# The first block of the passes and the split of the matrices, moved into attention's last steps, in a one-core hybrid layer

## The chip, the core and the metric

The kernel runs on one core of one Trainium2 chip. The metric is the device time of one execution, in microseconds (us). The core has five engines that run their own instruction streams and wait for each other on semaphores: TensorE (PE in the profile; its weight loads are PEld), VectorE (DVE), ScalarE (ACT), GpSimd (POOL) and SyncE (SP), which here only issues DMA transfers.

## The reference

Four layers, each added to x of shape (4, 2048, 256), each on a layer norm of x: causal attention with 16 heads of 16, a feed-forward layer, a layer that mixes each row with a decayed sum of the rows before it, and the same feed-forward layer again.

```
x = x + attn_a(layernorm(x))   # softmax(mask(q k^T) / 4) v, then @ W_o + b_o
x = x + ffn(layernorm(x))      # h = butterfly(x @ W_exp + b_exp); gelu(h + up_bias)
                               # then butterfly, @ W_con + b_con, + down_bias
x = x + attn_b(layernorm(x))   # sigmoid(r_in @ Wr^T) * (v_in @ Wv^T @ Wo^T)
x = x + ffn(layernorm(x))
```

A butterfly is ten linear stages, so the kernel multiplies it into the matrix beside it: one "up" matrix of 256 x 1024 before the gelu and one "down" matrix of 1024 x 256 behind it.

## The kernel before

Four phases follow each other: `consts_phase` builds the up and down matrices, `project_phase` makes q, k and v, `attention_phase` does the softmax and the product with v, and `block_passes` does all that is row-wise behind it. Each phase is a block of five streams, one per engine, and ends in a barrier of all five: no engine enters the next phase before every stream of this one has run out.

**Attention.** It runs over 16 units (a batch and four of its heads), each of 68 steps (`Steps`, a fixed table). In a step TensorE makes two banks of scores (line 1025), ScalarE takes their exponential (L1001) into `prob`, GpSimd zeroes what the causal mask forbids in tiles on the diagonal (L910), and some four steps later TensorE multiplies with v (L1081, `p_out`). VectorE meanwhile takes row maxima for scores to come, 46 steps ahead (L953). So in the last unit it has nothing more to reduce from step 22 on; TensorE then fills the place of those products with two products a step whose result nobody reads (`keep_warm`, L1104). Behind a group of 512 rows ScalarE copies the sum out (`o_t`, L1007), SP stores it to DRAM (`ctx`, L874) and spreads the softmax sums over the partitions (L877), VectorE inverts them (L985) and SP stores the inverse (`inv`, L881).

From step 24 of the last unit SP also fetches what the passes need (`fetch_for_passes`): `load_sums(t)` (L1716, `num`, four transfers) and `load_inverse(t)` (L1724, `inv_rows`, four transfers) are the unnormalised context and the inverse sums of block t; then W_o, the up and down matrices in four pieces, and the first eight blocks of x.

**The passes.** The rows are 16 blocks of 512, gone through twice (pass one: attention's W_o, residual, first feed-forward; pass two: the rest). What a block of pass one needs, in order: `normalise(t)` on GpSimd (num times inv_rows, L1732) and `add_bias(t)` (x plus b_o, L1738); `copy_a` on ScalarE and `low_half_of_context` on VectorE, which split the context into a rounded part and the remainder (L1455, L1356); `layer_product` on TensorE (L1562, `d_w`, 24 products with W_o); `front` on VectorE: residual (L1381), statistics (L1302, L1307), and, after `inverse_std` on GpSimd (L1274, L1276), the normalised rows (L1314); `turns_b` on TensorE (L1534), and the split of the turned rows (L1468 on ScalarE, L1363 on VectorE); `up` (L1580, `d_h`, 48 products into two banks in turn, with the gelu L1487 on ScalarE between: group m of six waits for gelu m-2), the split of the hidden rows (L1491, L1368), and `down` (L1592, `d_y`, 96 products). TensorE runs ahead: in the body of block t it does `up(t)`, `layer_product(t+1)`, 72 products of `down(t)`, `turns_b(t+1)`, and the last 24.

GpSimd's order in that body is fixed too: normalise and add_bias of block t+1, then `inverse_std` for block t, then `x_bias` (L1294). So `inverse_std(1, 1)` stands behind `normalise(2)` and `add_bias(2)`. SP issues for block 2 first the second half of x (eight blocks, L1242) and then its num and inv_rows.

Before the first body stands a prologue that splits W_o (L1499, L1423), the matrices (L1496, L1349), and takes block 0 through all steps up to the split of its turned rows:

```
            act.wait_ge(k.wo_loaded, 16)
            act.activation(wo_half[0][:], k.wo_raw, ACT.Copy).then_inc(wo_high, 1)
            copy_a(True, 0, 0)
            high_half_of_matrices()
            copy_b(True, 0, 0)
```

## Time and profile before

| | us |
|---|---|
| median of 3 runs | 2734.65 (2733.38 to 2737.73) |
| the profiled execution | 2735.26 |
| its span, first to last instruction | 2733.5 |
| TensorE busy | 2556.5 (94%) |
| VectorE busy | 2095.2 (77%) |
| ScalarE busy | 1703.6 (62%) |
| GpSimd busy | 561.7 (21%) |

The profiled execution lies 0.61 us above the median, and its span is 1.8 us shorter than its time. Busy time is an average over phases that have different limits, so a stage is read from the instructions in order of time (the timeline), where each row gives its start, its duration, engine and line, the tiles, the number of instructions merged into it, and in brackets how long the engine had been idle and what ended that. The granted clock is the share of TensorE's full clock of 2.4 GHz; 0.5 is its lower level, 1.2 GHz. In the 40 slices of the page TensorE stands at nine tenths or more nearly throughout; the two slices from 1708 to 1845 us, where attention ends and the passes begin, show 7.

### The profile page before, as it was taken

The page shows a single profiled execution, that of the slowest core. Times are in us where ns is not written, and L with a number is a line of the kernel's source. Part 1 is how long each engine was busy: PE and PEld are TensorE (multiplying, and loading weights), DVE is VectorE, ACT ScalarE, POOL GpSimd, SP SyncE. Part 2 cuts the span into 40 slices and gives each one's busy share as a digit, 9 for nine tenths or more (in the row PEclk, how much of TensorE's full clock was granted, in tenths as well). Part 3 has the DMA queues.
Part 4 walks back from the last instruction along what each step waited for, and adds up shares of the span by engine and source line. Part 5 has one row for each costly group of instructions (what it writes and reads, how often), then busy time and mean ns, then how long its engine had stood idle before and what let it go on. Part 6 is the DMA issues. An engine that isn't in the chain of part 4 may idle for free. (4 is left out here: it accounts for less than half of the span.)

```text
span 2733.5 us, 49596 instructions
## 1 busy us (share of the span) xinstructions
PE 2556.5 (94%) x18484; PEld 1597.0 (58%) x18484; DVE 2095.2 (77%) x3086; ACT 1703.6 (62%) x3167; POOL 561.7 (21%) x1208
## 2 busy tenths in 40 slices
PE   3998899999999999999999999779999999999999
PEld 2885333343344333434443343369999998888888
DVE  7667999999999999999999997054555567777774
ACT  4442577777777777777777777634443444555444
POOL 1110121122111211121211121143334221111111
PEclk7897799999999999999999999989999999999999
DMA  6693330333033303330332030320111000000000
GB/s 135 236 308 132 56 60 11 64 60 60 10 64 60 60 11 64 60 58 13 64 60 54 17 65 31 119 106 34 47 37 42 16 1 17 23 16 17 16 16 24
DMA packets 116444, 160.39 MB, mean 59 GB/s; under 512 B 42155, under 2 KB 75694, under 8 KB 110062
## 3 DMA queue, kind: packets, MB, share of 16 engines
q1 hardware_dynamic: 102750, 152.73, 22.7%
q10 hardware_dynamic: 13456, 4.50, 0.8%
q8 instruction: 148, 2.42, 0.4%
q14 instruction: 90, 0.74, 0.1%
HBM read 94.14 MB, written 61.34 MB: 57 GB/s over the span
## 5 line engine op out<-in xcount | busy, mean ns | idle before, releaser
L1001 ACT ACTIVATE prob<-p_score 128x512 f32<-128x512 f32 x2176 | 1132.6, 606 | 365.6 <-PE p_score L1025 365.2
L953 DVE TENSOR_REDUCE part_max<-p_peak 128x2 f32<-128x1024 f32 x896 | 1060.7, 1215 | 81.0 <-PE p_peak L1058 74.7
L1025 PE MATMUL p_score<-q_op,k_op 50*128 50x512 f32 (+3 forms) x2560 | 868.3, 417 | 58.9 <-DVE part_max L953 16.6
L1058 PE MATMUL p_peak<-k_op,q_op 48*128 48x512 f32 (+3 forms) x2560 | 873.7, 437 | 13.0 <-DVE part_max L953 10.3
L1025 PEld LDWEIGHTS p_score<-q_op,k_op 50*128 50x128 f32 x2560 | 405.8, 186 | 582.9 <-DVE part_max L953 322.1
L1081 PE MATMUL p_out<-prob,v_op 128*32 128x512 f32 (+3 forms) x5120 | 587.3, 540 | 0.0
L1058 PEld LDWEIGHTS p_peak<-k_op,q_op 48*128 48x128 f32 x2560 | 402.4, 190 | 28.8 <-DVE part_max L953 24.1
L1592 PE MATMUL d_y<-down_half,d_hidden 128*128 128x256 f32 x3072 | 381.9, 284 | 2.6 <-DVE d_hidden L1368 2.6
L1580 PE MATMUL d_h<-d_x_t,up_half 128*128 128x512 f32 x1536 | 370.2, 398 | 11.7 <-DVE d_x_t L1363 5.9
L1592 PEld LDWEIGHTS d_y<-down_half,d_hidden 128*128 128x128 f32 x3072 | 371.0, 190 | 4.0 <-DVE d_hidden L1368 3.1
L1580 PEld LDWEIGHTS d_h<-d_x_t,up_half 128*128 128x128 f32 x1536 | 285.6, 188 | 84.8 <-ACT d_gelu L1487 12.3
L910 POOL TENSOR_SCALAR_AFFINE_SELECT prob<-prob 128x256 f32<-128x256 f32 (+1 forms) x448 | 189.9, 439 | 529.9 <-ACT prob L1001 529.9
L1468 ACT ACTIVATE d_x_t<-d_turn 128x512 fp32r<-128x512 f32 x64 | 34.8, 596 | 368.7 <-PE d_turn L1534 368.7
L1368 DVE TENSOR_TENSOR d_hidden<-d_gelu,d_hidden 128x512 fp32r<-128x512 f32 x256 | 170.4, 686 | 105.0 <-ACT d_hidden L1491 105.0
L1487 ACT ACTIVATE d_gelu<-d_h,hidden_bias 128x512 f32<-128x512 f32 x256 | 174.5, 688 | 95.3 <-PE d_h L1580 95.1
L1081 PEld LDWEIGHTS p_out<-prob,v_op 128*32 128x32 f32 x5120 | 107.5, 108 | 159.4 <-issue 78.6
L956 DVE TENSOR_REDUCE part_max<-p_peak 128x8 f32<-128x1024 f32 x128 | 153.2, 1219 | 28.3 <-PE p_peak L1058 28.0
L1491 ACT ACTIVATE d_hidden<-d_gelu 128x512 fp32r<-128x512 f32 x256 | 156.1, 622 | 0.0
L928 POOL TENSOR_SCALAR big<-neg_max 128x16 f32<-128x16 f32 x64 | 16.2, 253 | 667.6 <-DVE neg_max L970 667.6
L1274 POOL TENSOR_SCALAR d_var_eps<-d_mean_var 128x4 f32<-128x4 f32 x48 | 15.3, 319 | 621.1 <-DVE d_mean_var L1307 621.1
L1049 PEld LDWEIGHTS p_peak<-above,pick 64*128 64x128 bf16 x1280 | 37.6, 95 | 152.7 <-DVE part_max L953 113.6
L1049 PE MATMUL p_peak<-above,pick 64*128 64x256 bf16 (+1 forms) x1280 | 115.1, 258 | 6.0 <-DVE part_max L953 2.2
(125 smaller groups left out, 2202.6 us busy)
## 6 DMA issues: line engine op xcount, KB each, us to landing
q_op<-q_parts SPq DMA_DIRECT2D x96, 256.0 KB, 7.5
k_op<-k_parts SPq DMA_DIRECT2D x96, 256.0 KB, 7.6
q_parts<-a_parts SPq DMA_DIRECT2D x32, 512.0 KB, 3.8
k_parts<-a_parts SPq DMA_DIRECT2D x32, 512.0 KB, 5.6
ctx<-o_t SPq DMA_DIRECT2D x64, 256.0 KB, 2.5
...
```

The lines of the kernel that those rows point to most:

```text
L910: ins = pool.affine_select(out=part, in_=part, compare_op=ALU.is_ge, fill=0.0, base=0, pattern=[[0, part.shape[1]], [1, P]], channel_multi ...
L953: dve.tensor_reduce(part_max[:, g, 2 * p:2 * p + 2, at], tile, AX.X, ALU.max)\
L956: dve.tensor_reduce(part_max[:, g, 2 * p:2 * p + 2, SLOTS - 1:SLOTS + 3], tile.rearrange("p b (x w) -> p b x w", w=P), AX.X, ALU.max)\
L1001: act.activation(prob[:, i % ST.PBUF, par, :], p_s[:, ST.place(z, s, par)], ACT.Exp, scale=SCALE)\
L1025: return pe.matmul(out[:, at:at + n], k_op[z][half(par, ROWS), p, kb * P:(kb + 1) * P], q_op[z][half(par, ROWS), p, q0:q0 + n], start=True ...
L1058: return pe.matmul(bank[:, at:at + n], q_op[y][half(par, PROD), p, q0:q0 + P], k_op[y][half(par, PROD), p, key:key + n], start=start, stop ...
L1081: return pe.matmul(p_o[32 * h:32 * h + 2 * HD, q0:q0 + n], v_op[y][:, kb, h, :], prob[:, slot, h % 2, at:at + n], start=start, stop=stop, ...
L1368: dve.tensor_tensor(hidden[1][:, m], gelu[:, m % RAW], hidden[0][:, m], ALU.subtract)\
L1487: act.activation(gelu[:, m % RAW], p_h[:, m % 2], ACT.Gelu, bias=k.hidden_bias[:, m:m + 1]).then_inc(gelu_done, 1)
L1491: act.activation(hidden[0][:, m - 1], gelu[:, (m - 1) % RAW], ACT.Copy).then_inc(h_high, 1)
L1580: ins = pe.matmul(p_h[:, m % 2], k.up_half[l][:, c, m * P:(m + 1) * P], x_t[r][:, c], start=(c == 0 and l + r == 0), stop=(c == CT - 1 and ...
L1592: ins = pe.matmul(p_y[:, a], hidden[l][:, m, a * P:(a + 1) * P], k.down_half[r][:, m], start=(m == 0 and l + r == 0), stop=(m == HT - 1 an ...
```

## The change

Block 0 of pass one, up to the split of its turned rows, and the splits of W_o and of the four pieces of the matrices are done in the last unit of attention, from step 28 on. The rounded copies that ScalarE made are made by VectorE (`tensor_copy`). TensorE does block 0's 24 products in steps 38 to 41 and its 8 transposes in steps 52 and 53, in the banks of `p_peak`; the products nobody reads move to its other two banks from step 51. GpSimd does `normalise(0)` and `add_bias(0)` ahead of the masks of steps 34 to 38 and `inverse_std` ahead of those of steps 63 to 67. The prologue of the passes is gone. The inverse of the very last group of attention is taken inside block 0 of the passes instead of at attention's end, and SP's waits for the stored context move to block 12. The second half of x is loaded two blocks at a time behind the loads of blocks 2 to 5. Some tiles and PSUM banks are placed elsewhere and shared by both phases.

```diff
+        assert sb.at <= k.map.first_block
+        p_o = ps("p_out", [P, BLK])
         p_s = ps("p_score", [P, ST.RING, BLK])
         p_m = ps("p_peak", [P, 4, BLK])
-        p_o = ps("p_out", [P, BLK])
+        p_turn = p_m[:, 0:2]
+        p_w = p_m[:, 2:4].rearrange("p b (t n) -> p (b t) n", n=D)
...
+        LAST_GROUP = (UNITS - 1, G - 1)
+        FETCH = 24
+        FIRST_TURN = 52
...
                     k.load_sums(sp, 0)
                     k.load_inverse(sp, 0)
                 elif i == 1:
+                    sp.dma_start(k.wo_raw, w.W_o.rearrange("(t p) n -> p t n", p=P)).then_inc(k.wo_loaded, 16)
+                elif i == 2:
+                    sp.dma_start(k.x_all[:, 0], k.x_tiles[0]).then_inc(k.x_zero, 16)
+                elif i < 7:
+                    dram, raw = k.pieces[i - 3][:2]
+                    sp.dma_start(raw, dram).then_inc(k.weights_loaded[i - 3], 16)
+                elif i == 7:
                     k.load_sums(sp, 1)
-                    sp.dma_start(k.wo_raw, w.W_o.rearrange("(t p) n -> p t n", p=P)).then_inc(k.wo_loaded, 16)
-                elif i < 6:
-                    dram, raw = k.pieces[i - 2][:2]
-                    sp.dma_start(raw, dram).then_inc(k.weights_loaded[i - 2], 16)
                 else:
-                    sp.dma_start(k.x_all[:, i - 6], k.x_tiles[i - 6]).then_inc(k.x_first, 16)
+                    sp.dma_start(k.x_all[:, i - 7], k.x_tiles[i - 7]).then_inc(k.x_first, 16)
+                if i == 14:
+                    wait(sp, k.scaled, 1)
+                    k.load_inverse(sp, 1)
...
+                    if (v, g) == LAST_GROUP:
+                        continue
...
+                if u == UNITS - 1 and FETCH <= s < FETCH + 7 + NBLK // 2:
+                    fetch_for_passes(s - FETCH)
             units(sp, step)
-            wait(sp, k.scaled, 1)
-            k.load_inverse(sp, 1)
-            for i in range(2):
-                sp.wait_ge(ctx_stored[i], 16 * G // 2 * UNITS)
-                sp.wait_ge(inv_stored[i], 16 * G // 2 * UNITS)
...
+            def first_block(s):
+                if s == FETCH + 4:
+                    k.normalise(pool, 0)
+                elif s == FETCH + 8:
+                    k.add_bias(pool, 0)
+                elif s == 46:
+                    k.inverse_std(pool, 1, 0)
...
 
         @block.vector
...
+            def first_block(s):
+
+                if s == FETCH + 9:
+                    wait(dve, k.wo_loaded, 16)
+                    wait(dve, peak_ready, N * UNITS)
+                    dve.tensor_copy(k.wo_half[0][:], k.wo_raw).then_inc(k.wo_high, 1)
+                    wait(dve, k.wo_high, 1)
+                    dve.tensor_tensor(k.wo_half[1][:], k.wo_raw, k.wo_half[0][:], ALU.subtract).then_inc(k.wo_low, 1)
+                elif s == FETCH + 10:
+                    wait(dve, k.scaled, 1)
+                    dve.tensor_copy(k.first_context[0][:], k.num[:, 0]).then_inc(k.copied_a, 1)
+                    wait(dve, k.copied_a, 1)
+                    dve.tensor_tensor(k.first_context[1][:], k.num[:, 0], k.first_context[0][:], ALU.subtract)\
+                        .then_inc(k.low_a, 1)
+                elif s in (FETCH + 12, FETCH + 14, FETCH + 16, FETCH + 18):
+                    i = (s - FETCH - 12) // 2
+                    _, raw, high, low = k.pieces[i]
...
+                    dve.tensor_copy(high, raw).then_inc(k.weights_high, 1)
+                    wait(dve, k.weights_high, i + 1)
+                    dve.tensor_tensor(low, raw, high, ALU.subtract).then_inc(k.weights_low, 1)
+                elif s == 44:
+                    wait(dve, k.w_ready, 1)
+                    wait(dve, k.biased, 1)
+                    for a in range(2):
...
+                    ins.then_inc(k.w_read, 1)
+                    wait(dve, k.w_read, 1)
...
+                elif s == 48:
+                    wait(dve, k.rstd_done[1], 1)
...
+                elif s == FIRST_TURN + 2:
+                    wait(dve, k.turn_b, 1)
+                    for c in range(CT):
+                        dve.tensor_copy(k.x_t[0][:, c], p_turn[:, c]).then_inc(k.copied_b, 1)
+                        wait(dve, k.copied_b, c + 1)
+                        dve.tensor_tensor(k.x_t[1][:, c], p_turn[:, c], k.x_t[0][:, c], ALU.subtract)\
+                            .then_inc(k.low_b, 1)
...
+                    if (v, g) == LAST_GROUP:
+                        continue
...
+                if u == UNITS - 1:
+                    first_block(s)
...
+            def keep_warm(s, par):
+                pe.matmul(p_m[:, par + (2 if s > FIRST_TURN - 2 else 0)], q_op[1][half(par, PROD), 0, 0:P], k_op[1][half(par, PROD), 0, 0:BLK],
                           start=True, stop=True, skip_group_check=True)
+
+            def first_block(s):
+                if 38 <= s < 38 + TT:
+                    a = s - 38
+                    if a == 0:
+                        wait(pe, k.wo_low, 1)
+                        wait(pe, k.low_a, 1)
+                    for c in range(CT):
+                        for l, r in HALVES:
+                            ins = pe.matmul(p_w[:, a], k.first_context[l][:, c, a * P:(a + 1) * P], k.wo_half[r][:, c],
+                                            start=(c == 0 and l + r == 0), stop=(c == CT - 1 and l == 1))
+                    if a == TT - 1:
+                        ins.then_inc(k.w_ready, 1)
+                elif s == FIRST_TURN - 2:
+                    wait(pe, k.w_read, 1)
+                elif FIRST_TURN <= s < FIRST_TURN + CT:
+                    c = s - FIRST_TURN
+                    wait(pe, k.xn_done[1], 1)
+                    for a in range(TT):
+                        ins = pe.transpose(p_turn[:, c, a * P:(a + 1) * P], k.first_xn[:, a, c * P:(c + 1) * P],
+                                           k.ident[:])
+                    if c == CT - 1:
+                        ins.then_inc(k.turn_b, 1)
...
-                if t == 2:
-
-                    wait(sp, weights_low, 4)
-                    wait(sp, wo_low, 1)
-                    for i in range(NBLK // 2, NBLK):
-                        sp.dma_start(resident(i), k.x_tiles[i]).then_inc(k.x_second, 16)
+                if t == 12:
+                    for i in range(2):
+                        sp.wait_ge(k.ctx_stored[i], 16 * GROUPS // 2 * UNITS)
+                        sp.wait_ge(k.inv_stored[i], 16 * GROUPS // 2 * UNITS)
                 if t > 1:
                     wait(sp, low_a, t - 1)
                     k.load_sums(sp, t)
                     wait(sp, scaled, t)
                     k.load_inverse(sp, t)
+                if t == 2:
+                    wait(sp, k.inv_ready, GROUPS * UNITS)
+                    apart(sp)
+                    sp.dma_start(k.inv[UNITS - 1, GROUPS - 1], k.inv_sums[:, (GROUPS - 1) % 2])\
+                        .then_inc(k.inv_stored[(GROUPS - 1) % 2], 16)
+
+                    wait(sp, weights_low, 4)
+                    wait(sp, wo_low, 1)
+                if 2 <= t < 6:
+                    for i in range(NBLK // 2 + 2 * t - 4, NBLK // 2 + 2 * t - 2):
+                        sp.dma_start(resident(i), k.x_tiles[i]).then_inc(k.x_second, 16)
...
-            def low_half_of_matrices():
-                for i, (_, raw, high, low) in enumerate(k.pieces):
-                    wait(dve, weights_high, i + 1)
-                    dve.tensor_tensor(low, raw, high, ALU.subtract).then_inc(weights_low, 1)
+            def last_inverse():
+
+                z = (GROUPS - 1) % 2
+                wait(dve, k.sums_spread[z], 16 * (GROUPS // 2) * UNITS)
+                wait(dve, k.inv_stored[z], 16 * ((GROUPS // 2) * UNITS - 1))
+                dve.reciprocal(k.inv_sums[:, z], k.sums[:, z]).then_inc(k.inv_ready, 1)
...
-            dve.wait_ge(wo_high, 1)
-            dve.tensor_tensor(wo_half[1][:], k.wo_raw, wo_half[0][:], ALU.subtract).then_inc(wo_low, 1)
-            low_half_of_context(0, 0)
-            front(True, 0, 0)
-            low_half_of_matrices()
-            low_half_of_turned(True, 0, 0)
...
+                    if along(first, b, j) == 0 and m == 1:
+                        last_inverse()
...
-            def high_half_of_matrices():
-                for i, (_, raw, high, _) in enumerate(k.pieces):
-                    wait(act, k.weights_loaded[i], 16)
-                    act.activation(high, raw, ACT.Copy).then_inc(weights_high, 1)
-
-            act.wait_ge(k.wo_loaded, 16)
-            act.activation(wo_half[0][:], k.wo_raw, ACT.Copy).then_inc(wo_high, 1)
-            copy_a(True, 0, 0)
-            high_half_of_matrices()
-            copy_b(True, 0, 0)
...
-                    if t == 0:
-                        wait(pe, wo_low, 1)
...
-            layer_product(True, 0, 0)
-            turns_b(True, 0, 0)
...
-        if t % (NBLK // 2) == 0:
-            pool.wait_ge(k.x_second if t else k.x_first, 16 * NBLK // 2)
+        if t == 0:
+            pool.wait_ge(k.x_zero, 16)
+        elif t == 1:
+            pool.wait_ge(k.x_first, 16 * (NBLK // 2 - 1))
+        elif t == NBLK // 2:
+            pool.wait_ge(k.x_second, 16 * NBLK // 2)
```

The order of the instructions shows where this puts them. First SP's queue in the last unit of attention, where the loads for the passes are issued (`num` and `inv_rows`: context and inverse sums of a block; `q_op`: the shift of the scores; `x_all`: the home of x, where W_o and the matrices are parked until split). Before:

```order
L1724 DMA inv_rows<-inv 64x1x512 x4
L867 DMA q_op_52<-shift_turned 2x4x128 [waits b_turn_done]
L867 DMA q_op_52<-shift_turned 2x4x128 x3
L1716 DMA num<-ctx 64x1x512 x4
L843 DMA x_all<-in_L_attn_a_W_o 128x2x256
L846 DMA x_all<-up_matrix_dram 128x1024 x2
L846 DMA x_all<-down_matrix_dram 128x1024 x2
L848 DMA x_all<-in_L_attn_a_x 128x4x256 x3
L881 DMA inv<-inv_sums 128x16 [waits b_inv_ready]
```

and now:

```order
L1811 DMA inv_rows<-inv 64x1x512 x4
L874 DMA q_op_52<-shift_turned 2x4x128 [waits b_turn_done]
L874 DMA q_op_52<-shift_turned 2x4x128 x3
L843 DMA x_all<-in_L_attn_a_W_o 128x2x256
L845 DMA x_all<-in_L_attn_a_x 128x4x256
L848 DMA x_all<-up_matrix_dram 128x1024 x2
L848 DMA x_all<-down_matrix_dram 128x1024 x2
L1803 DMA num<-ctx 64x1x512 x4
L852 DMA x_all<-in_L_attn_a_x 128x4x256
L890 DMA inv<-inv_sums 128x16 [waits b_inv_ready]
L852 DMA x_all<-in_L_attn_a_x 128x4x256 x6
L1811 DMA inv_rows<-inv 64x1x512 [waits scaled]
```

W_o now stands directly behind the shift, block 0 of x and the matrices follow it, and the second pair's `num` has moved behind them, with its `inv_rows` issued once `normalise(0)` is done.

Next, SP's queue at the barrier and at the start of the passes. Before:

```order
L877 DMA sums<-o_t 128x1x16 [waits b_inv_ready]
L881 DMA inv<-inv_sums 128x16 [waits b_inv_ready]
L1724 DMA inv_rows<-inv 64x1x512 [waits scaled]
L1724 DMA inv_rows<-inv 64x1x512 x3
L764 UNCONDITIONAL_BRANCH [waits b_ctx_stored1,b_inv_stored1,b_inv_stored0,b_ctx_stored0]
L1233 UNCONDITIONAL_BRANCH [waits barrier_Pool_Activation_PE_DVE_SP_release]
L1242 DMA x_all<-in_L_attn_a_x 128x4x256 [waits d_wo_low,d_weights_low]
L1242 DMA x_all<-in_L_attn_a_x 128x4x256 x7
L1716 DMA num<-ctx 64x1x512 [waits d_low_a]
L1716 DMA num<-ctx 64x1x512 x3
```

and now:

```order
L884 DMA sums<-o_t 128x1x16 [waits b_inv_ready]
L764 UNCONDITIONAL_BRANCH
L1321 UNCONDITIONAL_BRANCH [waits barrier_Pool_Activation_PE_DVE_SP_release]
L1803 DMA num<-ctx 64x1x512 [waits d_low_a]
L1803 DMA num<-ctx 64x1x512 x3
L1811 DMA inv_rows<-inv 64x1x512 [waits scaled]
L1811 DMA inv_rows<-inv 64x1x512 x3
L1337 DMA inv<-inv_sums 128x16 [waits b_inv_ready]
L1344 DMA x_all<-in_L_attn_a_x 128x4x256 [waits d_wo_low,d_weights_low]
L1344 DMA x_all<-in_L_attn_a_x 128x4x256
```

No load and no wait for a stored result stands ahead of the barrier any more, and block 2's `num` and `inv_rows` are issued ahead of two blocks of x instead of behind eight.

Last, GpSimd's queue around `normalise(0)` (`AFFINE_SELECT` on `prob` is the mask). Before:

```order
L910 AFFINE_SELECT prob<-prob 128x2x128 [waits b_prob_ready]
L910 AFFINE_SELECT prob<-prob 128x2x128
L910 AFFINE_SELECT prob<-prob 128x4x128 [waits b_prob_ready]
L1732 TENSOR_TENSOR num<-num,inv_rows 128x1024 [waits sums_loaded0,inverse_loaded]
L1738 TENSOR_TENSOR x_all<-x_all,row_bias 128x256 [waits x_first]
L1738 TENSOR_TENSOR x_all<-x_all,row_bias 128x256 x3
L764 UNCONDITIONAL_BRANCH
L1269 UNCONDITIONAL_BRANCH [waits barrier_Pool_Activation_PE_DVE_SP_gather]
```

and now:

```order
L953 TENSOR_TENSOR shift_cols<-neg_max,shift_cols 128x2x2x2 [waits b_split_step]
L1819 TENSOR_TENSOR num<-num,inv_rows 128x1024 [waits sums_loaded0,inverse_loaded]
L1829 TENSOR_TENSOR x_all<-x_all,row_bias 128x256 [waits x_zero]
L1829 TENSOR_TENSOR x_all<-x_all,row_bias 128x256 x3
L914 AFFINE_SELECT prob<-prob 128x2x128 [waits b_prob_ready] x3
L914 AFFINE_SELECT prob<-prob 128x2x128
L914 AFFINE_SELECT prob<-prob 128x2x128 [waits b_prob_ready]
L914 AFFINE_SELECT prob<-prob 128x2x128
L914 AFFINE_SELECT prob<-prob 128x4x128 [waits b_prob_ready]
L1835 TENSOR_SCALAR d_var_eps<-d_mean_var 128x4 [waits d_stats_done1]
L1837 TENSOR_TENSOR d_rstd<-d_var_eps,minus_half 128x4 [waits d_eps_added1]
```

`normalise(0)` and `add_bias(0)` were the last instructions of attention; they now stand ahead of seven masks of the last unit.

## Rows read from the trace of the kernel before

**Rows 1.** Timeline, end of attention: start us, duration us, engine, line, tiles, count [idle before]

```profile
1757.19 0.60 ACT L1007 ACTIVATE o_t<-p_out 128x512 f32<-128x512 f32 x1 [1.52 <-PE p_out L1081]
...
1758.27 0.56 SPq L877 DMA_DIRECT2D sums<-o_t  x1
...
1760.81 2.23 SPq L1724 DMA_DIRECT2D inv_rows<-inv  x4
1763.80 0.63 ACT L1499 ACTIVATE d_wo_half<-x_all 128x512 fp32r<-128x512 f32 x1 [6.02 <-PEq L764]
```

**Rows 2.** Timeline, prologue of the passes and start of block 0

```profile
1776.88 2.34 POOL L1732 TENSOR_TENSOR num<-num,inv_rows 128x1024 f32<-128x1024 f32 x1
...
1782.11 6.70 POOL L1294 TENSOR_TENSOR d_x_bias<-d_x_mid,row_bias 128x256 f32<-128x256 f32 x4
...
1784.60 1.06 ACT L1455 ACTIVATE d_a_t<-num 128x1024 fp32r<-128x1024 f32 x1
1784.82 3.41 DVE L1349 TENSOR_TENSOR down_half<-x_all,down_half 128x1024 fp32r<-128x1024 f32 x2
1785.67 1.28 ACT L1487 ACT_TABLE_LOAD   x1
...
1789.47 10.89 PE L1580 MATMUL d_h<-d_x_t,up_half 128*128 128x512 f32 x40 [5.88 <-DVE d_x_t L1363]
1792.44 0.69 ACT L1487 ACTIVATE d_gelu<-d_h,hidden_bias 128x512 f32<-128x512 f32 x1 [5.48 <-PE d_h L1580]
```

**Rows 3.** Timeline, from the second half of x to `up` of block 1

```profile
1788.25 6.72 SPq L1242 DMA_DIRECT2D x_all<-in_L_attn_a_x  x8
...
1802.08 0.40 PE L1562 MATMUL d_w<-d_wo_half,d_a_t 128*128 128x256 f32 x2
...
1812.13 2.38 POOL L1732 TENSOR_TENSOR num<-num,inv_rows 128x1024 f32<-128x1024 f32 x1 [23.32 <-DMA inv_rows<-inv]
...
1820.08 1.97 PE L1534 MATMUL d_turn<-ident,d_xn 128*128 128x128 f32 x8 [6.43 <-DVE d_xn L1314]
1820.10 2.79 POOL L1294 TENSOR_TENSOR d_x_bias<-d_x_mid,row_bias 128x256 f32<-128x256 f32 x4 [1.55 <-DVE d_xn L1314]
...
1825.24 11.36 PE L1580 MATMUL d_h<-d_x_t,up_half 128*128 128x512 f32 x48
```

**Rows 4.** Timeline of TensorE, `layer_product(2)` to `up` of block 2

```profile
1836.44 0.41 PE L1562 MATMUL d_w<-d_wo_half,d_a_t 128*128 128x256 f32 x2
...
1839.32 8.69 PE L1592 MATMUL d_y<-down_half,d_hidden 128*128 128x256 f32 x72
...
1847.85 1.03 PE L1534 MATMUL d_turn<-ident,d_xn 128*128 128x128 f32 x8
...
1851.56 11.36 PE L1580 MATMUL d_h<-d_x_t,up_half 128*128 128x512 f32 x48
```

**Rows 5.** Timeline by engine, late steps of attention's last unit

```profile
1712.53 0.41 POOL L910 TENSOR_SCALAR_AFFINE_SELECT prob<-prob 128x256 f32<-128x256 f32 x1 [15.36 <-ACT prob L1001]
...
1717.61 1.06 PE L1081 MATMUL p_out<-prob,v_op 128*32 128x512 f32 x8
...
1735.33 0.25 DVE L985 RECIPROCAL inv_sums<-sums 128x16 f32<-128x16 f32 x1 [37.00 <-DMA sums<-o_t]
...
1742.17 0.50 PE L1025 MATMUL p_score<-q_op,k_op 50*128 50x512 f32 x1 [0.21 <-ACT prob L1001]
```

**Rows 6.** Timeline of SP's issues, the same unit

```profile
1703.59 2.46 SPq L1716 DMA_DIRECT2D num<-ctx  x4
```

**Rows 7.** DMA issues there: tiles, count, KB each, us from issue to landing

```profile
x_all<-in_L_attn_a_W_o SPq DMA_DIRECT2D x1, 256.0 KB, 12.5
```

**Rows 8.** Windows: us, busy us of PE, PEld, DVE, ACT, POOL, clock, DMA, GB/s

```profile
1758.00:1762.00 4.00, 0.00 (x0) 0.00 (x0) 0.25 (x1) 0.00 (x0) 3.47 (x5) 0.96 0.21 70
1762.00:1766.00 4.00, 0.00 (x0) 0.00 (x0) 1.28 (x2) 2.20 (x3) 0.00 (x0) 0.50 0.24 93
...
1814.00:1818.00 4.00, 0.00 (x0) 0.00 (x0) 0.00 (x0) 0.00 (x0) 3.92 (x7) 0.78 0.26 101
```

162 lines of the change are left out of this document (101 added, 61 removed).

## The prediction

> **What bounds the kernel now.** I read the page first: TensorE is busy nearly throughout, and the two slices that show 7 lie where attention ends and the passes begin. All that this change touches lies there, so the reader should next go to the timeline of that stretch. [Rows 1] show attention's end: the last `p_out` is done when `o_t` starts at 1757.19, SP spreads the sums until 1758.83 (1758.27 + 0.56), and then issues `inv_rows` of block 1 until 1763.04; ScalarE starts the prologue 0.76 us later, behind the barrier. [Rows 2] show a chain of short steps that hop between engines, at whose end the first `up` starts at 1789.47. TensorE mostly waits through these 32 us. [Rows 3] show a second hole: `layer_product(1)` starts at 1802.08, `up` of block 1 only at 1825.24, 23.16 us on. In [rows 4], the same stretch a block later takes 15.12 us (1836.44 to 1851.56). Of the difference of 8.04 us TensorE was idle for 6.43, waiting for VectorE's normalised rows. Those waited for GpSimd's `inverse_std(1, 1)`, which stands behind `normalise(2)`, and that waited 23.32 us for `inv_rows` of block 2, issued behind 6.72 us of issues for x. The other 1.61 us are the clock: eight transposes took 1.97 us behind the hole and take 1.03 in the steady state.
>
> **The change part by part.** Times are on the clock of the profiled execution.
>
> *Block 0's products in attention, a loss.* 24 products cost 2.88 us in the steady state (1836.44 to 1839.32) and eight transposes 1.03 [rows 4]. TensorE is all but full in these steps: a pair of steps leaves it 0.21 us idle [rows 5]. The products touch two pairs, the transposes one: 2.88 + 1.03 - 3 x 0.21 = 3.3 us longer. The ends are 2.5 (the longer rhythm hides a fifth more) and 3.9 (no idle time is used).
>
> *VectorE's copies.* A subtraction of 128 x 1024 took 1.71 us (3.41 for two [rows 2]); a copy reads one input less, so I take 1.71 as its upper end and half of that as its lower. Context and four pieces are five copies and five subtractions, W_o half of one each: at most 18.8 us. The residual, the two passes of the statistics and the normalised rows, and the copy and subtraction of the turned rows go over no more than this width, six times at most 1.71: 10.3 us. VectorE sat idle for 37.00 us up to the inverse of step 54 [rows 5]. I cost all of it at nothing; if that cover were gone, the price is this sum, up to 29 us.
>
> *What TensorE waits for in step 38.* It needs W_o split and the context split. SP is free to issue W_o at 1703.59, where the second `num` was issued before [rows 6]. In the run before, W_o landed 12.5 us behind its issue [rows 7], with that `num` ahead of it. Landing between at once and 12.5 us behind 1703.6 ends at the latest at 1716.1; two short and two long VectorE instructions behind it, up to 5.1 us, give at the latest 1721.2. TensorE is in step 38 just ahead of the `p_out` at 1717.61 [rows 5]. I take a landing in the front two thirds, because the transfer ahead of it is gone: no wait. The other end, 4 us, is kept for the range. The context needs the same `num` and `inv_rows` as before, and 2.34 us of `normalise(0)` [rows 2].
>
> *The masks.* Behind `normalise(0)` and `add_bias(0)` now stand seven masks; the first ran at 1712.53, and the first product that needs one at 1717.61 [rows 5]. Those two cost GpSimd 2.34 and about 2.8 us (the add of this shape took 2.79 [rows 3]). I take no wait; the price if they are late is under the rivals.
>
> *The barrier.* Nothing stands on SP behind the sums any more. End of attention 1758.83 + 3.3, plus the barrier's 0.76 [rows 1]: the passes start at 1762.9. The inverse of the last group is out of this path; it needs a transfer that lands while `up(0)` runs, and nobody reads it before block 12.
>
> *Block 0's `up`.* It can start at once, but its third group waits for the first gelu, and ScalarE's queue now begins with `copy_a(1)`, which waits for `normalise(1)`. That is 2.34 (GpSimd) + 1.06 (copy) + 1.28 (table) + 0.69 (gelu) = 5.37 [rows 2] and some 0.15 of handing over: 1768.4. The first two groups fit into this, and at 1.2 GHz nearly: before, group one took 2.97 us behind the hole (1789.47 to 1792.44). Then six groups of the eight that take 11.2 us from 1825.24 to 1836.44 [rows 3, 4]: 8.4. So `layer_product(1)` starts at 1776.8, not 1802.08: **25.3 us** gained, with the loss of 3.3 already in it.
>
> *Block 2's loads.* `num` of block 2 is issued when the passes start, `inv_rows` when `normalise(1)` is done, 2.4 us later. Eight such transfers carry 1 MB; while only they run, 101 GB/s are moved [rows 8], so I estimate 10 us: landed at about 1773. GpSimd then needs 2.38 + 2.79 and is free at 1778.2, while the products of block 1, ahead of its statistics, end at 1776.8 + 2.88 = 1779.7. The hole should close: **8.0 us** gained, 6.43 of waiting and 1.61 of clock.
>
> *The clock.* TensorE has nothing between attention's end and 1762.9, some 2.5 us, runs two groups, and waits again. Behind the stop at 1757 the granted clock was still 0.96 up to 1762 and then 0.50; behind the stop before 1814 it was 0.78 within the next four us [rows 8]. So the lower level, 1.2 GHz, may or may not come. I take it once, at the price of the second hole: 1.6 us lost.
>
> Sum: 25.3 + 8.0 - 1.6 = 31.7 us; 2735.26 - 31.7 = **2703.6 us**. The profiled execution lay 0.61 above its median, well within the sum's own errors, so I keep that number.
>
> **Rivals.**
>
> *GpSimd or W_o late, attention stretched.* GpSimd's four adds took 6.70 us while VectorE's long subtractions ran and 2.79 alone [rows 2, 3]: a factor of 2.4. Now its normalise, adds and masks meet VectorE's copies. If all of it is stretched, 2.34 + 2.79 + 2 x 0.41 = 5.95 becomes 14.3 us. It can begin at about 1706: the issues of block 0's `num` and `inv_rows` and of the shift stand ahead of 1703.59 [rows 6], each like the 2.46 us there, so they began at 1696.2, and 1 MB takes the same 10 us. It ends at 1720.5, and the product that needs the masks, at 1717.61 plus 1.4 for the first products, waits 1.5 us; each pair of masks behind them adds about as much. With a late W_o instead it is 4. Together: 2 to 6 us, 2706 to 2710. Against it: the four pieces land after W_o, so the long copies mostly come later. The Trainium skill speaks against this change here (page "SBUF — State Buffer", section "Who interferes with whom"): one pair of SBUF ports is shared by VectorE and GpSimd, and a copy in a two-port mode, or an instruction with two SBUF inputs against a GpSimd one that reads SBUF, holds it whole while the other is blocked. By that rule the trace agrees: the 6.70 us stand beside subtractions with two SBUF inputs.
>
> *The second hole stays.* Before, the transposes came 7.95 us behind the start of `normalise(2)` (1812.13 to 1820.08 [rows 3]). They are due 8.53 us behind the products' end (1839.32 to 1847.85 [rows 4]), at 1788.2; if `inv_rows` land behind 1780, TensorE waits again. At worst 8.0 us are not gained: 2711.6. For it: contention made this transfer late before. Against it: x is now behind it in the queue.
>
> *Slower: the late steps wait for the matrices.* VectorE splits the four pieces ahead of block 0's residual, in order, and TensorE waits in step 50 for that residual before it goes on with attention's scores. Every us by which the pieces come too late holds attention itself. From step 39 at 1717.61 [rows 5] it is some 30 steps to the end at 1757.19 [rows 1], 1.3 us a step; so step 50 comes at about 1717.6 + 14.3 + 2.9 for the products = 1735. Behind the last piece VectorE needs three long instructions, 5.1 us. So it decides from a landing at about 1730, and the kernel is slower than before once the pieces land 31.7 us later, at 1762. Against it: the pieces stand right behind W_o, which took 12.5 us.
>
> *It does nothing it says*: some other wait holds the passes back until the old time, say the barrier. Against it: all that stands ahead of it is in the order of instructions above.
>
> **How the numbers follow.** Forecast 0.62 (2699 to 2706, with or without the clock's 1.6, and 2.5 to 3.9 in attention); attention stretched 0.18; second hole 0.12; slower 0.03; nothing moved 0.03; faster still 0.02. The range is 2698 to 2712: from the forecast with no clock loss and the lower end in attention, and 2 us for what the view doesn't show, up to the second hole. A measurement can tell about 0.2%, 5.5 us, from no change: all cases but the two of 0.03 are faster by more.
>
> **What would show it.** Right: `d_h` starts at about 1763 and its third group at 1768; the late steps keep 1.3 us each but for six; `layer_product(1)` at about 1777, and 15 us on `up` of block 1 with no idle time ahead of its transposes. Wrong: idle time of TensorE in steps 38 to 42 or 50 to 53; `inv_rows` still the releaser of `normalise(2)` with TensorE waiting; a first gelu later than 5.5 us behind the barrier.

## The result and the profile after

| | us |
|---|---|
| before, median of 4 runs | 2734.02 (2733.23 to 2737.73) |
| changed, median of 4 runs | 2703.32 (2701.98 to 2706.13) |
| ratio, 95% interval | 0.9884 (0.9871 to 0.9896) |
| changed, profiled execution and its span | 2702.72, 2701.0 |

The forecast, 2703.6, is met within 0.3 us. Only part of the reasons are those of the prediction: in the profiled execution two terms were too good by 7 us together, and a loss that didn't come and gains that nobody foresaw gave as much back. The rows of the changed kernel in order of time (columns as in [rows 1]), first attention around step 38 by engine, then the passes' first two blocks, then a block of the steady state and the end:

```profile
1711.02 2.38 POOL L1819 TENSOR_TENSOR num<-num,inv_rows 128x1024 f32<-128x1024 f32 x1 [15.12 <-DMA inv_rows<-inv]
1713.36 4.86 POOL L1829 TENSOR_TENSOR x_all<-x_all,row_bias 128x256 f32<-128x256 f32 x4
1718.17 7.55 POOL L914 TENSOR_SCALAR_AFFINE_SELECT prob<-prob 128x256 f32<-128x256 f32 x7
...
1711.56 2.13 DVE L981 CAST wo_half<-x_all 128x512 fp32r<-128x512 f32 x1 [14.49 <-DMA x_all<-in_L_attn_a_W_o]
1713.72 1.11 DVE L983 TENSOR_TENSOR wo_half<-x_all,wo_half 128x512 fp32r<-128x512 f32 x1
1714.75 1.22 DVE L986 CAST first_context<-num 128x1024 fp32r<-128x1024 f32 x1
1716.00 1.63 DVE L988 TENSOR_TENSOR first_context<-num,first_context 128x1024 fp32r<-128x1024 f32 x1
...
1695.45 1.07 PE L1148 MATMUL p_out<-prob,v_op 128*32 128x512 f32 x8
1717.78 0.95 PE L1182 MATMUL p_peak<-wo_half,first_context 128*128 128x256 f32 x6 [2.31 <-DVE first_context L988]
1761.24 2.41 PE L1148 MATMUL p_out<-prob,v_op 128*32 128x512 f32 x32
1766.30 4.58 PE L1654 MATMUL d_h<-x_t,up_half 128*128 128x512 f32 x12 [2.65 <-PEq L764]
1771.74 8.46 PE L1654 MATMUL d_h<-x_t,up_half 128*128 128x512 f32 x36 [0.87 <-ACT d_gelu L1574]
1780.04 0.40 PE L1636 MATMUL d_w<-wo_half,d_a_t 128*128 128x256 f32 x2
1785.16 8.90 PE L1666 MATMUL d_y<-down_half,d_hidden 128*128 128x256 f32 x72 [2.10 <-DVE d_hidden L1460]
1797.63 5.63 PE L1654 MATMUL d_h<-x_t,up_half 128*128 128x512 f32 x24
...
1823.80 11.07 PE L1654 MATMUL d_h<-x_t,up_half 128*128 128x512 f32 x48
1916.08 8.83 PE L1666 MATMUL d_y<-down_half,d_hidden 128*128 128x256 f32 x72
1924.75 1.04 PE L1610 MATMUL d_turn<-ident,d_xn 128*128 128x128 f32 x8
2672.18 11.07 PE L1654 MATMUL d_h<-x_t,up_half 128*128 128x512 f32 x48
2685.88 11.78 PE L1666 MATMUL d_y<-down_half,d_hidden 128*128 128x256 f32 x96 [2.62 <-DVE d_hidden L1460]
```

VectorE's and GpSimd's rows of block 0 in the passes:

```profile
1779.88 2.40 POOL L1819 TENSOR_TENSOR num<-num,inv_rows 128x1024 f32<-128x1024 f32 x1 [5.30 <-DMA inv_rows<-inv]
1782.25 4.15 POOL L1829 TENSOR_TENSOR x_all<-x_all,row_bias 128x256 f32<-128x256 f32 x4
...
1780.12 4.98 DVE L1460 TENSOR_TENSOR d_hidden<-d_gelu,d_hidden 128x512 fp32r<-128x512 f32 x3 [0.67 <-ACT d_hidden L1578]
```

And its windows (columns as in [rows 8]):

```profile
1718.00:1722.00 4.00, 4.00 (x24) 2.37 (x23) 3.93 (x4) 1.09 (x2) 4.00 (x5) 0.63 0.74 200
1766.00:1770.00 4.00, 3.70 (x10) 3.00 (x11) 0.00 (x0) 1.35 (x2) 3.77 (x4) 0.60 0.17 46
```

The same rows of the kernel before that don't stand above, to subtract from:

```profile
1696.71 1.07 PE L1081 MATMUL p_out<-prob,v_op 128*32 128x512 f32 x8
1754.72 2.40 PE L1081 MATMUL p_out<-prob,v_op 128*32 128x512 f32 x32
...
2703.07 11.36 PE L1580 MATMUL d_h<-d_x_t,up_half 128*128 128x512 f32 x48
2717.05 13.14 PE L1592 MATMUL d_y<-down_half,d_hidden 128*128 128x256 f32 x96 [2.62 <-DVE d_hidden L1368]
```

The balance of the two profiled executions, whose spans differ by 2733.5 - 2701.0 = 32.5 us:

- **Before the change's first step**, 1.3 us: the `p_out` at 1696.71 stands at 1695.45. Nothing is changed there; two executions differ by this much.
- **Attention is longer.** From that `p_out` to the end of the last one it took 60.4 us before and 68.2 now: 7.8 longer, not 3.3. A part of this is one execution's: in e5, e6 and e11 below, whose attention is the changed kernel's, it is 6.9, 7.1 and 6.1 longer.
- **The passes' start.** From the last `p_out` to the first `up` 2.65 us, to `layer_product(1)` another 13.74 (1766.30 to 1780.04). Predicted were 2.5 and 13.9.
- **The second block.** From `layer_product(1)` to its `up` 17.59 us (1780.04 to 1797.63) where 15.12 was predicted and 23.16 stood before [rows 3]. Altogether `up` of block 1 comes 27.6 us earlier than at 1825.24, 26.3 without the 1.3.
- **The steady state is faster**, which nothing in the prediction foresaw: `up` of block 2 to the last `up` took 851.5 us (1851.56 in [rows 4] to 2703.07) and takes 848.4.
- **The end**, from the last `up` on, is 1.6 us shorter; 1.4 of it are the last 96 products.

### The profile page after: what moved, and what is told of

Its sections match the earlier page's. It is cut to its first block and busy times, and to the rows that moved or that the text cites. A ratio compares the mean times of both kernels' runs of the same rounds, so it can differ in the third digit from the quotient of the medians.

```text
span 2701.0 us, 49599 instructions
## 1 busy us (share of the span) xinstructions
PE 2546.6 (94%) x18484; PEld 1594.5 (59%) x18484; DVE 2103.1 (78%) x3093; ACT 1697.6 (63%) x3159; POOL 565.5 (21%) x1208
## 5 line engine op out<-in xcount | busy, mean ns | idle before, releaser
L1654 PE MATMUL d_h<-x_t,up_half 128*128 128x512 f32 x1536 | 362.4, 393 | 9.6 <-ACT d_gelu L1574 6.9
L1654 PEld LDWEIGHTS d_h<-x_t,up_half 128*128 128x128 f32 x1536 | 286.0, 189 | 75.0 <-ACT d_gelu L1574 13.7
L1555 ACT ACTIVATE x_t<-d_turn 128x512 fp32r<-128x512 f32 x62 | 33.7, 597 | 352.6 <-PE d_turn L1610 352.6
```

Source lines behind the costliest of these rows:

```text
L1654: ins = pe.matmul(p_h[:, m % 2], k.up_half[l][:, c, m * P:(m + 1) * P], x_t[r][:, c], start=(c == 0 and l + r == 0), stop=(c == CT - 1 and ...
```

## The experiments

Times are medians; each stands beside runs of the kernel before on the same chip, whose medians were 2733.8 to 2735.9. Differences of 1 to 2 us lie within the intervals, so where they matter the rows of the trace decide.

**Where the steady state's 3 us come from: places in memory.**

*e1, only the order in PSUM, on the kernel before:*
```diff
-        p_turn = ps("turn", [P, CT, BLK])
         p_h = ps("h", [P, 2, BLK])
         p_y = ps("y", [P, TT, D])
+        p_turn = ps("turn", [P, CT, BLK])
```

> The kernel before, with one edit: the passes take their PSUM tiles in the order in which the changed kernel takes them (the hidden and the output accumulators ahead of the turned rows). Question: in the changed kernel 48 products of `up` take 10.91 us from start to start in the steady state where they took 11.20 before, and 72 of `down` 8.67 where they took 8.53; over the passes this gives some 3.3 us that nothing in the prediction foresaw. Theory A, the place in PSUM: the 10.91 and 8.67 come back here, the period of a block in the first pass is 26.17 and not 26.32, and the time is about 3.3 us below the kernel before, 2730.7. Rival B, the place of the tiles in SBUF: the periods stay 26.32, 11.20 and 8.53, and the time stays at 2734.0 within its noise of 2 us.

Measured 2734.55 beside 2734.6, ratio 1.0001 (0.9992 to 1.0009); 48 products of `up` still take 11.20 us from start to start, 72 of `down` 8.54. PSUM is out.

*e2, only the order in SBUF, on the kernel before:* `hidden` and `x_t` are taken first, then `a_t`, `a_low`, `x_mid`, `x_bias`, `xn`, `gelu`, `mix_rows`, `diff`, `state`, `wo_half`.

> The kernel before, with one edit: the passes take their SBUF tiles in an order near to that of the changed kernel (the hidden and the turned rows first). Rival B, the place in SBUF: `up` goes from 11.20 to 10.91 us, the period of a block from 26.32 to 26.17, and the time by about 3.3 us, to 2730.7. Theory A, the place in PSUM: all of these stay, 2734.0 within 2 us. If neither this run nor the one with PSUM moves the period, the cause lies in the order of instructions of the passes.

Measured 2731.42, ratio 0.9986 (0.9977 to 0.9995). `up` 10.91 and `down` 8.73, and from `up` of block 2 to the last one 848.4 us as in the changed kernel (the two starts below). The place in SBUF is the cause, and it takes with one hand what it gives with the other.

```profile
1852.92 11.07 PE L1580 MATMUL d_h<-d_x_t,up_half 128*128 128x512 f32 x48
...
2701.36 11.07 PE L1580 MATMUL d_h<-d_x_t,up_half 128*128 128x512 f32 x48
```

```diff
+        sb("pad", [P, 8])
         mix_rows = sb("mix_rows", [P, TT, D])
```

> The kernel before, with one tile of 32 bytes put behind `state`, whose rows end 32 bytes past a multiple of 64. Everything behind it moves by 32 bytes: x_mid, x_bias, xn, x_t, hidden and gelu begin at multiples of 64, as x_t and hidden do in the changed kernel. The order of the tiles and all instructions stay. With the tiles in the other order, but the old PSUM, `up`'s products fell from 395 to 390 ns each, `down`'s rose from 282 to 285, and the time fell by 3.2 us; with PSUM alone nothing moved. Theory, the address's remainder by 64 bytes: 390 and 285 come back here with these 32 bytes alone, and the time falls by about 3 us, to 2731.5. Rival, the distance between the tiles or their neighbours: 395 and 282 stay, 2734.6 within 1.5 us.

Measured 2723.22 beside 2734.76, ratio 0.9955 (0.9942 to 0.9967): 11.5 us from an empty tile. The sign for `down` was wrong: it did not rise to 285 ns, it got faster. In the timeline of this kernel, in most blocks of pass one, 48 of `up` take 10.98 to 11.01 us from start to start and 72 of `down` 8.20 (in pass two they take 8.67, where they took 8.71 before):

```profile
1927.59 11.17 PE L1581 MATMUL d_h<-d_x_t,up_half 128*128 128x512 f32 x48
1938.60 0.40 PE L1563 MATMUL d_w<-d_wo_half,d_a_t 128*128 128x256 f32 x2
...
1941.46 8.36 PE L1593 MATMUL d_y<-down_half,d_hidden 128*128 128x256 f32 x72
1949.66 1.03 PE L1535 MATMUL d_turn<-ident,d_xn 128*128 128x128 f32 x8
```

*e10, a second pad of 32 bytes between `x_t` and `hidden`.*

> The kernel before with two tiles of 32 bytes: the one behind `state`, and a second one between x_t and hidden. x_t then begins at a multiple of 64 bytes, hidden (and gelu) 32 bytes behind one, as before. Theory of the remainder, each product by its own operand: `up` takes 390 ns (x_t aligned) and `down` 282 (hidden as before); 1536 x 5 ns = 7.7 us less than before, so 2727. If the two go together (the products only share one bandwidth), 390 and 285 as with one pad, 2731.5. If the remainder has nothing to do with it, 395 and 282, 2734.6.

Measured 2731.75, ratio 0.9989 (0.998 to 0.9998). `up` is back at 11.20, although `x_t` lies as in e9, and `down` takes 8.57 to 8.66. None of the three expectations gave these rows: each product does not go by its own operand alone. Between e9 and e10 only `hidden`, `gelu` and the small statistics behind them lie 32 bytes apart.

*e11, the changed kernel moved by 64 bytes.* There `hidden` and `x_t` begin at multiples of 256, as `up_half` and `down_half` do; in e9 they lie 64 behind one.
```diff
-        shelf = Shelf(nc, k.map.attention_early, k.map.attention)
+        shelf = Shelf(nc, k.map.attention_early + 64, k.map.attention + 64)
...
-        shelf = Shelf(nc, k.map.attention + 8 * 1024, k.map.first_block)
+        shelf = Shelf(nc, k.map.attention + 64 + 8 * 1024, k.map.first_block)
...
-    early = Shelf(nc, k.map.attention, k.map.attention + 8 * 1024)
+    early = Shelf(nc, k.map.attention + 64, k.map.attention + 64 + 8 * 1024)
```

> The changed kernel with hidden, x_t and all other tiles of the passes behind them moved by 64 bytes; block 0's early tiles, the matrices and all instructions stay. In the changed kernel these tiles begin at multiples of 256 bytes, as do the matrices; in the kernel before they stand 32 bytes behind one, and with its one pad 64 bytes behind one, which made 72 products of `down` take 8.20 us where they took 8.54 before and 8.68 in the changed kernel. Theory P, the remainder by 256 against the matrices': `down`'s 72 go to about 8.2 here too, `up`'s 48 stay within 10.9 to 11.0, and the time falls by some 8 us (11.5 that the pad gave, less the 3.2 that the changed kernel's places already have), to 2695. Theory R, the remainder by 64 alone (both have zero): nothing moves, 2703.3 within 2 us, and the 8.20 belong to something else in that layout, as the tiles' neighbours.

Measured 2694.11 beside 2735.92, ratio 0.9846 (0.9833 to 0.986), 9 us below the changed kernel. In pass one the `down` of every second block takes 8.19, as expected, and, not as expected, 8.50 in the blocks between (with an `up` of 10.98 there and 11.20 in the others); one of the former:

```profile
1966.18 8.34 PE L1666 MATMUL d_y<-down_half,d_hidden 128*128 128x256 f32 x72
1974.37 1.03 PE L1610 MATMUL d_turn<-ident,d_xn 128*128 128x128 f32 x8
```

`up` of block 2 to the last one: 851.5 us before, 848.4 changed, 841.3 in e9, 850.5 in e10, 843.4 in e11. Of e11's 9 us by the medians its trace thus shows 5.0 there. That the tiles' places change the products' rate is shown: between e9 and e10, and between the changed kernel and e11, nothing else differs. That the remainder by 256 is what counts is a reading of four places and not shown, and the place is not all: e12 below, with the tiles where e11 has them, takes 8.19 in every block of pass one and 839.8 us in all. What waits for what in SBUF is open, and whether `gelu` or `hidden` is the tile that counts was not tried apart.

**What lengthened attention.**

*e3, the four pieces split in steps 49 to 52 instead of 36 to 42:*
```diff
-                elif s in (FETCH + 12, FETCH + 14, FETCH + 16, FETCH + 18):
-                    i = (s - FETCH - 12) // 2
+                elif 49 <= s < 53:
+                    i = s - 49
```

> The changed kernel with the split of the four pieces on VectorE in steps 49 to 52, behind block 0's normalised rows, instead of steps 36 to 42. In the changed kernel attention grew by some 7.8 us and not by the 3.3 predicted; GpSimd's seven masks took 7.55 us, and ScalarE and TensorE waited behind them three times. Theory, the two engines hold each other up: without the pieces beside them the seven masks take about 3 us, ScalarE's three idle times of 2.84, 2.99 and 1.47 us behind the scores shrink to less than 0.5 each, the granted clock stays above 0.95 in these steps, and the kernel is 3 to 4.5 us faster than the changed one, 2699 to 2700. Rival, the masks are late because they stand behind `normalise(0)` and the late transfer of inv_rows, whatever VectorE does: the masks still hold TensorE, and the time stays at 2703.3 within 2 us. The pieces themselves are needed only at the start of the passes, 14 steps on, so that moving them costs nothing by either theory.

Measured 2704.32, ratio 0.989 (0.9876 to 0.9903). My theory named a true effect and the wrong culprit. Without the pieces beside them the seven masks took 2.78 us and not 7.55, and it gained nothing: TensorE's wait in step 38 stayed, and the lower clock behind it lasted longer, so that attention was 9.1 us longer than before (timeline, then windows):

```profile
1718.83 2.78 POOL L914 TENSOR_SCALAR_AFFINE_SELECT prob<-prob 128x256 f32<-128x256 f32 x7
...
1718.43 1.62 PE L1182 MATMUL p_peak<-wo_half,first_context 128*128 128x256 f32 x6 [2.30 <-DVE first_context L988]
```
```profile
1718.00:1720.00 2.00, 1.57 (x8) 1.38 (x8) 0.28 (x1) 0.00 (x0) 2.00 (x5) 0.50 0.70 185
```

In the changed kernel, too, the trace shows TensorE without a gap from 1717.78 until behind the last of these masks, at 1725.72. What I had taken for waits on masks, ScalarE's idle times of 2.84, 2.99 and 1.47 us behind the scores, were TensorE's wait of 2.31, then its lower clock, and then the products themselves (in e13 below, at full clock, these idle times are 1.06, 1.49 and 1.49). In e5, e6 and e11 TensorE's weight loads did wait for a mask, but only for 0.2 to 0.3 us at a time.

*e4, block 0's work eight steps later, GpSimd's part behind the masks* (normalise in step 39, the bias in 40, inverse_std 54; products in 46 to 49, residual 52, normalised rows 56; transposes 60):

> The changed kernel with block 0's work eight steps later: GpSimd normalises and adds the bias in steps 39 and 40, behind all masks but the last few, TensorE takes the 24 products in steps 46 to 49 and the transposes in step 60, and VectorE's parts follow in the same distance. W_o and the context are then split long before TensorE asks for them. Both theories of the attention's stretch (masks stretched beside VectorE; masks queued behind late work) expect the idle times behind the scores to go, and attention to grow by about 3.3 us where it grew by 7.8: 2698.8, 4.5 us faster than the changed kernel. If the growth is the products themselves (slower products, clock), attention still grows by some 7 us, and the time stays at 2703 within 2 us. The danger is a late residual: TensorE then waits ahead of step 60's transposes by up to 3 us, which would show as idle time in steps 56 to 60.

Measured 2700.04, ratio 0.9875 (0.9861 to 0.9888). From the `p_out` named above to the last one's end it took 64.4 us, 3.9 longer than before, with the granted clock at 1.00 throughout. W_o landed as late as ever, but with GpSimd all but idle beside it (one short mask) VectorE's two instructions on it took a fraction:

```profile
1712.08 0.43 DVE L981 CAST wo_half<-x_all 128x512 fp32r<-128x512 f32 x1 [14.54 <-DMA x_all<-in_L_attn_a_W_o]
1712.54 0.69 DVE L983 TENSOR_TENSOR wo_half<-x_all,wo_half 128x512 fp32r<-128x512 f32 x1
```

*e13, only GpSimd's add_bias(0) moved, behind the first masks:*
```diff
-                elif s == FETCH + 8:
+                elif s == 41:
                     k.add_bias(pool, 0)
```

> The changed kernel with GpSimd's add_bias(0) in step 41, behind the first masks, instead of step 32; all else stays. In the changed kernel VectorE needed 6.1 us from W_o's landing to the split context that TensorE waits for in step 38 (2.13, 1.11, 1.22 and 1.63 us), beside GpSimd's normalise(0) and the four adds; in the run with the masks first, where GpSimd sat idle beside them, W_o's two took 0.43 and 0.69. Theory, the wait of 2.31 us comes from VectorE being held up by GpSimd: with the masks (one input) in place of the adds (two inputs) beside them, the last three take some 0.75, 0.9 and 1.3 us, the context is ready about 1 us earlier, TensorE waits 1.2 to 1.5 us, and the time is 1 to 2 us below the changed kernel's (more, if the clock then stays up in steps 38 to 42). Rival, W_o's late landing alone: the wait stays at 2.3 us within 0.3, and the time at 2703.3. The adds, now beside the pieces, would show stretched to 7 us or more, and cost nothing, since block 0's residual comes in step 44.

Measured 2700.69 beside 2733.8, ratio 0.9878 (0.9861 to 0.9894).

```profile
1713.25 6.76 POOL L914 TENSOR_SCALAR_AFFINE_SELECT prob<-prob 128x256 f32<-128x256 f32 x7
...
1711.45 2.14 DVE L981 CAST wo_half<-x_all 128x512 fp32r<-128x512 f32 x1 [13.68 <-DMA x_all<-in_L_attn_a_W_o]
1713.63 0.78 DVE L983 TENSOR_TENSOR wo_half<-x_all,wo_half 128x512 fp32r<-128x512 f32 x1
1714.33 0.89 DVE L986 CAST first_context<-num 128x1024 fp32r<-128x1024 f32 x1
1715.25 1.30 DVE L988 TENSOR_TENSOR first_context<-num,first_context 128x1024 fp32r<-128x1024 f32 x1
...
1716.70 0.95 PE L1182 MATMUL p_peak<-wo_half,first_context 128*128 128x256 f32 x6 [0.52 <-DVE first_context L988]
...
1763.74 3.00 PE L1654 MATMUL d_h<-x_t,up_half 128*128 128x512 f32 x12 [2.65 <-PEq L764]
1769.22 9.84 PE L1654 MATMUL d_h<-x_t,up_half 128*128 128x512 f32 x36 [2.48 <-ACT d_gelu L1574]
```

With the masks in place of the adds beside it, VectorE had the context split 5.1 us behind W_o's landing and not 6.1 (1711.45 to 1716.55, 1711.56 to 1717.63), as expected. TensorE's wait fell from 2.31 to 0.52, more than expected; 0.7 of this is the execution, in which TensorE came that much later (the `p_out` of 1695.45 at 1696.15) to the same landing. The clock stayed at 1.00 in steps 38 to 42, and attention grew by 4.5 us and not 7.8 (6.1 to 7.1 in the three other traces of the unchanged attention). W_o's cast, beside `normalise(0)`, stayed at 2.14; what got shorter are the three instructions that the adds no longer stand beside. The mechanism is that the two engines hold each other up, on VectorE's side. The masks were slow here as well (6.76) and held nobody; the adds, expected at 7 us or more, took 5.66.

**The second block.**

*e5, x's second half again ahead of block 2's loads:*
```diff
+                if t == 2:
+                    wait(sp, weights_low, 4)
+                    wait(sp, wo_low, 1)
+                    for i in range(NBLK // 2, NBLK):
+                        sp.dma_start(resident(i), k.x_tiles[i]).then_inc(k.x_second, 16)
```
(and the two loads a block taken out again)

> The changed kernel with one part undone: all eight blocks of x's second half are loaded ahead of block 2's num and inv_rows, as before. The prediction priced this part at 8.0 us (6.43 us of idle time and 1.61 us of clock): by it the hole ahead of block 1's transposes is back and the time is 2711. Rival, read from the trace of the changed kernel: normalise(2), now at 1779.88, comes some 7.7 us later (in the run before it stood 23.9 us behind the first issue of x), its adds end at about 1793, and inverse_std(1, 1) at 1794, 0.6 us later than the transposes began in the changed kernel; with VectorE's normalised rows TensorE waits 2 to 3 us there, but its wait of 2.10 us for `hidden`, which stood beside that normalise(2), goes. The time is then 2703 to 2706, and the part was worth at most a third of its price, because the passes now start earlier by themselves and the transfer has longer to land.

Measured 2707.46, ratio 0.99 (0.9886 to 0.9913). My rival was wrong about the hole: it is back with 6.35 us, and so is the half clock behind it. The prediction's price is right for the hole itself, but not for the time: 4.1 us by the medians and not 8.0.

```profile
1791.40 2.38 POOL L1818 TENSOR_TENSOR num<-num,inv_rows 128x1024 f32<-128x1024 f32 x1 [15.52 <-DMA inv_rows<-inv]
...
1767.60 4.51 PE L1653 MATMUL d_h<-x_t,up_half 128*128 128x512 f32 x12 [2.64 <-PEq L764]
1784.20 8.83 PE L1665 MATMUL d_y<-down_half,d_hidden 128*128 128x256 f32 x72
1799.38 1.97 PE L1609 MATMUL d_turn<-ident,d_xn 128*128 128x128 f32 x8 [6.35 <-DVE d_xn L1403]
1804.77 0.40 PE L1653 MATMUL d_h<-x_t,up_half 128*128 128x512 f32 x1
```

From the first `up` to that of block 1 it takes 37.2 us where the changed kernel takes 31.3. The 5.8 between them are the 8.0 less the 2.10 us of waiting for `hidden`, which this kernel doesn't have: `d_y` starts without a wait. (The profiled execution, 2711.38, was the slowest of four.)

*e6, inverse_std(1, 1) ahead of normalise(2) for block 1:*
```diff
+                if t == 1:
+                    inverse_std(1, t)
                 if after and after[0]:
...
-                if t:
+                if t > 1:
                     inverse_std(1, t)
```

> The changed kernel with GpSimd's inverse_std(1, 1) ahead of normalise(2) in its queue, for block 1 alone. In the changed kernel VectorE's last three splits of block 0's hidden rows took 4.98 us instead of 2.07, beside normalise(2), and TensorE waited 2.10 us for them ahead of `down`. Theory, the two engines hold each other up there: normalise(2) comes behind the statistics, the three splits take about 2.1 us, the wait of TensorE goes, and the time falls by 2.1 us, to 2701.2. Rival, the splits are late for another reason (ScalarE's copies): they stay at 5 us, and the time stays at 2703.3. normalise(2) has 11 us until block 2's layer product needs it, so by either theory its own delay costs nothing.

Measured 2702.14, ratio 0.9877 (0.9862 to 0.9892). The wait of 2.10 went (the three splits of `hidden` took 0.69 and, for two, 1.29), and half of it came back elsewhere: normalise(2) now stood beside VectorE's normalised rows.

```profile
1787.58 4.66 DVE L1406 TENSOR_SCALAR d_xn<-d_x_mid,d_mean_var,d_rstd 128x256 f32<-128x256 f32 x4 [1.63 <-issue]
...
1787.46 2.40 POOL L1821 TENSOR_TENSOR num<-num,inv_rows 128x1024 f32<-128x1024 f32 x1
1792.29 1.09 PE L1612 MATMUL d_turn<-ident,d_xn 128*128 128x128 f32 x8 [0.95 <-DVE d_xn L1406]
```

Those four instructions on `d_xn` took 1.38 us in the changed kernel, and 4.66 here. Net 1.1 us by the trace.

**Together.**

*e8, e4's and e6's edits, and normalise(1) and add_bias(1) in step 58 of attention:*

> The changed kernel with three edits together: block 0's work eight steps later behind the masks (alone 3.3 us by the medians), inverse_std(1, 1) ahead of normalise(2) (alone 1.2 us), and, new here, normalise(1) and add_bias(1) in step 58 of attention, so that ScalarE's copy_a(1) finds its rows ready when the passes start. What the third is worth: theory A, the prediction's, in which the path over GpSimd and ScalarE sets the third group of `up(0)` and hides the half clock of the first two: it falls by normalise(1)'s 2.37 us, and the time is 2703.3 - 3.3 - 1.2 - 2.4 = 2696.4. Theory B: the first two groups, which took 4.58 us at half clock from the passes' start, become the bound; then only the 0.87 us go that TensorE waited behind them, and the time is 2697.9. In the trace, A shows the third group at 3.2 us behind the passes' start, B at 4.6 to 4.7 with no wait ahead of it.

Measured 2697.15, ratio 0.9861 (0.9847 to 0.9874), between the two. In the trace `layer_product(1)` comes 11.31 us behind the first `up`, 2.43 sooner than in the changed kernel, as A had it:

```profile
1762.76 11.48 PE L1659 MATMUL d_h<-x_t,up_half 128*128 128x512 f32 x48 [2.64 <-PEq L764]
1774.07 0.40 PE L1641 MATMUL d_w<-wo_half,d_a_t 128*128 128x256 f32 x2
```

But the clock stayed at 1.00 there, so that it doesn't tell A from B. e13 does, on the other side: its first two groups ran at full clock (3.00 us, not 4.58), and the third started 5.48 us behind the passes' start, where it took 5.44 at half clock. GpSimd and ScalarE set it, not the clock.

*e12, e8 and e11's 64 bytes:*

> The three edits of the run with all together, and the 64 bytes. If the two act on different stretches, their gains add: by theory P 2697 - 8 = 2689, by theory R 2697.

Measured 2687.22 (2686.62 to 2688.56) beside 2735.92, ratio 0.9825 (0.9812 to 0.9839). The gains add (6.2 of e8 and 9.2 of e11 by the medians), and this version beats both kernels: 16 us below the changed one.

## Why the prediction was right, and where it was not

- **Block 0's products in attention, 3.3 (2.5 to 3.9): right in size.** Where nothing else disturbs them they cost 3.9 us (e4, e8), the end at which no idle time is used.
- **"I take a landing in the front two thirds ...: no wait": failed.** W_o landed at 1711.56, 9.2 us behind its issue at 1702.34, where two thirds of the 12.5 in [rows 7] are 8.3 (8.2 to 9.5 in the nine traces with the early W_o). **"Up to 5.1 us" for VectorE behind it: failed**, it took 6.1 beside GpSimd, and the excess lies in W_o's two: 2.13 and 1.11 us, taken at most 0.86 each. The landing alone is not the cause: in e5 it came within the 8.3, and TensorE still waited 1.37 us. In the changed kernel it waited 2.31 us, the prediction's own sign of being wrong, and then ran at a granted clock of 0.63 (1718 to 1722). So attention's 7.8 instead of 3.3 are 3.9 of products, 2.3 of waiting and, as what is left, 1.6 beside the lower clock; e11 had a wait of 1.70 and the clock at 1.00, and grew by 6.1.
- **The rival "GpSimd or W_o late, attention stretched"** came true within its 2 to 6 us, though by VectorE's being held up and hardly by the masks. The rule that the prediction cites of the Trainium skill (page "SBUF — State Buffer", section "Who interferes with whom") agrees with these runs: W_o's cast took 0.43 us in e4 and 2.13 in the changed kernel, where it ended 0.3 behind `normalise(0)`; seven masks took 2.78 in e3 and 7.55. I had used it for GpSimd's being held up; it works both ways, and the side that mattered was the copies that the change had put on VectorE, which I had taken to be free to run because VectorE had been idle. Idle was not the same as free of GpSimd.
- **The barrier and block 0's `up`: right.** 2.65 us to the passes, third group 5.44 behind them (predicted 5.5), `layer_product(1)` at 13.74 (13.9).
- **The clock's 1.6: it came and cost nothing.** The first two groups ran at 0.60 (1766 to 1770), inside the time that they waited for the gelu anyway. In e13 the clock fell behind the longer idle time instead (2.48 us, then a granted clock of 0.50 from 1769 to 1771), and the 36 products that followed took 9.84 us, not 8.46: there the price was paid, 1.4.
- **Block 2's loads, 8.0: right for the hole (e5), but what stood in its place was overlooked.** `inv_rows` landed 13.6 us behind the passes' start (1779.88 behind 1766.30), not the estimated 10, which still closed the hole. But normalise(2) and its adds, made early, ran beside VectorE's splits of `hidden`, which took 4.98 us instead of some 2, and `down` waited 2.10. With the steady state's other times that is 17.59 for 15.12, not the 15 us that were to show the prediction right. I had worked out when GpSimd would be free, and not what it would run beside until then.
- **Not foreseen:** 3.1 us in 29 blocks, from the tiles' new places in SBUF (e2); 1.6 at the end and 1.3 at the start, which differ between executions.

So -4.5 and -2.5 against +1.6, +3.1, +1.6, +1.3 and 0.2 of block 1's shorter round: 31.7 predicted, 32.5 in the two profiles (30.7 by the medians). To `up` of block 1, where the prediction's terms end, the change gave 26.3 us of the 31.7; alone this is 2709, the upper part of what the rival gave. That the median lies on the forecast is luck.
